# A recurrent, attention and expert kernel: the value product makes its own sum row, the gates move from VectorE to ScalarE and GpSimd

## The edit

The normalised rows `nrm_a` get a 97th column per pair of sequences, with their sum over the steps (`hs` on VectorE); columns 93 to 95 stay zero. The value product reads all 97 columns, so its output has the sum row, and one copy takes rows 0 to 96 to `v1`. The steps `vs` (TensorE) and `vrow` (ScalarE) go; the factor four moves into the constant row of `pm`. The guard of the head norms (`rqk`) becomes a Relu with a bias on ScalarE, and the Ln behind it adds the bound back. The weights of the two best experts are finished by an Ln and an Exp on ScalarE and three small products and sums on GpSimd; the VectorE step `gate` goes. All five order lists are new, TensorE's with new banks.

```diff
-        four = sb("four", [TOUT, 1])
-        neps_col = sb("neps_col", [P, 1])
+        neps_neg = sb("neps_neg", [P, 1])
+        neps_big = sb("neps_big", [P, 1])
-        nrm = {s: sb(f"nrm_{s}", [P, COLS]) for s in "af"}
+        nrm_a = sb("nrm_a", [P, NPAIR, KROW + 1])
+        nrm_f = sb("nrm_f", [P, COLS])
+        oh1 = sb("oh1", [TOUT, GB, NX])
         ORDER = {
...
+                    g.memset(v1[KROW:KROW + 1, :, :, 0:1], float(TOUT)).then_inc(pads, 1)
...
                 if s == "split":
-                    need(g_, "dve ffn.gate")
+                    need(g_, "act ffn.topexp", "dve ffn.oh1")
+                    g.tensor_tensor(gate[:], oh1[:], st[:, 6, :, None].broadcast_to([TOUT, GB, NX]), ALU.mult).then_inc(me, 1)
+                    need(g_, "pool ffn.w1")
+                    g.tensor_tensor(gate_rest[:], oh0[:], gate[:], ALU.add).then_inc(me, 1)
+                    need(g_, "pool ffn.w", "act ffn.toprec")
+                    g.tensor_tensor(gate[:], gate_rest[:], st[:, 3, :, None].broadcast_to([TOUT, GB, NX]), ALU.mult).then_inc(me, 1)
+                    need(g_, "pool ffn.gate")
...
+                if s == "rqk":
+                    need(g, "pe att.n2")
+                    need(g, "pe att.nq", back=1)
+                    a.activation(qk_norm[:], out_of("att.n2", g)[:, 0, 0:COLS // 2], ACT.Relu, bias=neps_neg[:]).then_inc(me, 1)
                 if s == "lnorm":
-                    need(g, "dve att.rqk")
-                    a.activation(qk_norm[:], qk_norm[:], ACT.Ln, scale=2.0 ** 24).then_inc(me, 1)
+                    need(g, "act att.rqk")
+                    a.activation(qk_norm[:], qk_norm[:], ACT.Ln, scale=2.0 ** 24, bias=neps_big[:]).then_inc(me, 1)
                 if s == "v1":
-                    src = out_of("att.v", g)[0:TOUT, 0, :].rearrange("m (q h d) -> m q h d", q=NPAIR, d=HD)
-                    a.activation(v1[0:TOUT, :, :, 1:HD + 1], src, ACT.Copy).then_inc(me, 1)
-                if s == "vrow":
-                    need(g, "pe att.vs")
-                    for b in range(2):
-                        ins = a.activation(v1[KROW:KROW + 1, 2 * b:2 * b + 2, :, 0:HD + 1].rearrange("o q h d -> o (q h) d"),
...
+                    src = out_of("att.v", g)[0:KROW + 1, 0, :].rearrange("m (q h d) -> m q h d", q=NPAIR, d=HD)
+                    a.activation(v1[:, :, :, 1:HD + 1], src, ACT.Copy).then_inc(me, 1)
...
+                if s == "topln":
+                    need(g, "act ffn.topexp")
+                    need(g, "act ffn.toprec", back=1)
+                    a.activation(st[:, 2, :], st[:, 6, :], ACT.Ln, bias=1.0).then_inc(me, 1)
+                if s == "toprec":
+                    need(g, "act ffn.topln")
+                    need(g, "pool ffn.gate", back=1)
+                    a.activation(st[:, 3, :], st[:, 2, :], ACT.Exp, scale=-1.0).then_inc(me, 1)
...
                 if s == "v":
-                    need(g, "dve att.hn")
+                    need(g, "dve att.hs")
                     for q in range(NPAIR):
-                        ins = mm(o[0:TOUT, 0, q * P:(q + 1) * P], hn[:, q * TOUT:(q + 1) * TOUT], wv_bd[:],
+                        ins = mm(o[0:KROW + 1, 0, q * P:(q + 1) * P], nrm_a[:, q, :], wv_bd[:],
-                if s == "vs":
-                    need(g, "act att.v1")
-                    for b in range(2):
-                        r = KROW - 32 * b
-                        ins = mm(o[r:r + 1, 0, 0:4 * H * (HD + 1)], four[:],
-                                 v1[0:TOUT, 2 * b:2 * b + 2, :, 0:HD + 1].rearrange("m q h d -> m (q h) d"),
                 if s[0] == "y":
-                    need(g, "act att.vrow", f"act att.pm{q}0", f"act att.pm{q}1")
+                    need(g, "act att.v1", f"act att.pm{q}0", f"act att.pm{q}1")
...
-                    v.memset(t_[KROW:KROW + 1], 1.0).then_inc(made, 1)
+                    v.memset(t_[KROW:KROW + 1], 4.0).then_inc(made, 1)
+            v.memset(nrm_a[:, :, TOUT:KROW], 0.0).then_inc(made, 1)
...
-                if s == "rqk":
-                    need(g, "pe att.n2")
-                    need(g, "pe att.nq", back=1)
-                    ts(qk_norm[:], out_of("att.n2", g)[:, 0, 0:COLS // 2], neps_col[:, 0:1], None, ALU.max).then_inc(me, 1)
+                if s == "hs":
+                    need(g, "dve att.hn")
+                    v.tensor_reduce(nrm_a[:, :, KROW], nrm_a[:, :, 0:TOUT], AX_X, ALU.add).then_inc(me, 1)
...
-                if s == "gate":
-                    need(g, "act ffn.topexp")
-                    need(g, "pool ffn.lo", back=1)
-                    step(ts(rsum, st[:, 6], 1.0, None, ALU.add), "den")
-                    step(v.reciprocal(st[:, 1], rsum), "r0")
-                    step(tt(key, key, spread(st[:, 6]), ALU.mult), "w1")
-                    step(tt(key, oh0[:], key, ALU.add), "w")
-                    tt(gate[:], key, spread(st[:, 1]), ALU.mult).then_inc(me, 1)
```

More of the change, by code:

```diff
@@ L175, in audio_tower @@
         h_mid = [sb(f"h_mid{i}", [P, COLS]) for i in range(2)]
-        nrm = {s: sb(f"nrm_{s}", [P, COLS]) for s in "af"}
+        KROW = 96
+        HEAD = HD + 1
+        nrm_a = sb("nrm_a", [P, NPAIR, KROW + 1])
+        nrm_f = sb("nrm_f", [P, COLS])
         cen_sq = {s: sb(f"cen_sq_{s}", [P, COLS]) for s in "af"}
@@ L182, in audio_tower @@
         q_exp = sb("q_exp", [P, NPAIR, 4, TOUT])
-        KROW = 96
-        HEAD = HD + 1
         v1 = sb("v1", [KROW + 1, NPAIR, 2 * H, 32])
@@ L562, in audio_tower @@
                  for j, n, r in (("cen", 2, f"act {w}.sq"), ("var", 1, f"act {w}.lnv"), ("rs", 2, f"dve {w}.hn"))}
-        JOBS |= {"att.qk": (2, "act att.qkb"), "att.n2": (1, "dve att.rqk"), "att.nq": (2, "dve att.hat"), "att.v": (1, "act att.v1"),
-                 "att.vs": (1, "act att.vrow"), "att.nrow": (1, "act att.nln"), "att.proj": (1, "dve att.mid"),
-                 "ffn.rh": (2, "act ffn.rh"), "ffn.lg": (1, "dve ffn.gate"), "ffn.gT": (1, "act ffn.gateT"),
+        JOBS |= {"att.qk": (2, "act att.qkb"), "att.n2": (1, "act att.rqk"), "att.nq": (2, "dve att.hat"), "att.v": (1, "act att.v1"),
+                 "att.nrow": (1, "act att.nln"), "att.proj": (1, "dve att.mid"),
+                 "ffn.rh": (2, "act ffn.rh"), "ffn.lg": (1, "dve ffn.top"), "ffn.gT": (1, "act ffn.gateT"),
                  "ffn.o": (1, "dve ffn.fin"), "ffn.oT": (1, "act ffn.out")}
@@ L576, in audio_tower @@
                  "dve ffn.top": ["sum", "rsum", "key0", "kmax0", "oh0", "rest", "m1", "eq1", "key1", "kmax1", "oh1", "diff"],
-                 "dve ffn.gate": ["den", "r0", "w1", "w", "gate"],
-                 "pool ffn.split": ["hi", "mid", "rest", "lo"]}
+                 "pool ffn.split": ["w1", "w", "gate", "hi", "mid", "rest", "lo"]}
         PARTS |= {f"pool {u}.three": ["left", "mid", "three"] for u in UNITS}
@@ L584, in audio_tower @@
         NORM_STEPS = ["pe cen", "act sq", "pe var", "act lnv", "act rstd", "pe rs", "dve hn"]
-        ATT_STEPS = NORM_STEPS + ["pe qk", "act qkb", "act qksq", "pe n2", "dve rqk", "act lnorm",
-                                  "act rnorm", "pe nq", "dve hat", "pe v", "act v1", "pe vs", "act vrow", "pool qe"]
+        ATT_STEPS = NORM_STEPS + ["pe qk", "act qkb", "act qksq", "pe n2", "act rqk", "act lnorm",
+                                  "act rnorm", "pe nq", "dve hat", "dve hs", "pe v", "act v1", "pool qe"]
         for q_ in range(4):
@@ L590, in audio_tower @@
         FFN_STEPS = NORM_STEPS + ["pe rh", "act rh", "pe lg", "dve route1", "act prexp", "dve top",
-                                  "act topexp", "dve gate", "pool split", "pe gT", "act gateT"]
+                                  "act topexp", "act topln", "act toprec", "pool split", "pe gT", "act gateT"]
         for k_ in range(NEP):
@@ L865, in prepare @@
                     pool.wait_ge(pads, 2)
+                    g.memset(v1[KROW:KROW + 1, :, :, 0:1], float(TOUT)).then_inc(pads, 1)
+                    pool.wait_ge(pads, 3)
                     g.memset(v1[0:TOUT, :, :, 0:1], 1.0).then_inc(me, 1)
@@ L1036, in attention @@
                     need(g, *(f"pe att.y{q}" for q in range(4)), back=1)
-                    src = out_of("att.v", g)[0:TOUT, 0, :].rearrange("m (q h d) -> m q h d", q=NPAIR, d=HD)
-                    a.activation(v1[0:TOUT, :, :, 1:HD + 1], src, ACT.Copy).then_inc(me, 1)
-                if s == "vrow":
-                    need(g, "pe att.vs")
-                    for b in range(2):
-                        ins = a.activation(v1[KROW:KROW + 1, 2 * b:2 * b + 2, :, 0:HD + 1].rearrange("o q h d -> o (q h) d"),
-                                           out_of("att.vs", g)[KROW - 32 * b:KROW - 32 * b + 1, 0, 0:4 * H * (HD + 1)].rearrange(
-                                               "o (h d) -> o h d", d=HD + 1), ACT.Copy)
-                    ins.then_inc(me, 1)
+                    src = out_of("att.v", g)[0:KROW + 1, 0, :].rearrange("m (q h d) -> m q h d", q=NPAIR, d=HD)
```

(64 more changed lines are left out.)

## The computation

```python
h = ssm_layers(x)                      # 3 layers, 375 -> 187 -> 93 steps
h = h + attn(layernorm(h), ...)
h = h + ffn(layernorm(h), ...)

# attn (H = 8 heads of D = 8)
v1 = concatenate([ones, v], axis=-1)
qn = normalize(q) * (scale * temperature); kn = normalize(k) * scale   # t / max(norm, 1e-12)
vN = v1 / N
vsum = sum(vN, axis=-2)[:, :, None, :]
y = 0.5 * einsum(qn, qn, kn, kn, vN) + scale**2 * einsum(qn, kn, vN) + scale**4 * vsum
out = (y[..., 1:] / y[..., :1]) @ Wproj.T + bproj

# ffn (6 experts, the best 2 of a softmax)
top_w, top_i = top_k(softmax(relu(f @ w1 + b1) @ w2 + b2), 2)
routing_weights = softmax(top_w)       # 1/(1+e) and e/(1+e), e = exp(p1 - p0)
combined = sum(expert_out[top_i] * routing_weights)
```

## Where the time went without the edit

| what | value |
|---|---|
| median of three runs | 657.79 us |
| the profiled execution, its time and its span | 659.24 us, 657.5 us |
| TensorE busy (matmul) | 582.7 us, 89% of the span |
| VectorE busy | 553.2 us, 84% |
| ScalarE busy | 531.6 us, 81% |
| GpSimd busy | 410.6 us, 62% |
| chain that ended last | TensorE 54%, ScalarE 16%, VectorE 10%, GpSimd 7%, issue 5% |
| granted TensorE clock, 33 to 66 and 66 to 100 us | 0.69, 0.70 |
| granted TensorE clock, 100 to 600 us | 1.00 |

### Its profile

One profiled execution on the slowest core, in us unless ns is written; L12 is line 12 of the kernel. 1 busy time (PEld: TensorE's weight loads), 2 busy tenths in 40 slices (PEclk: granted clock), 3 DMA queues, 4 the chain that ended last, 5 costly groups with the idle time before them and its releaser, 6 DMA issues.

```text
span 657.5 us, 22993 instructions
## 1 busy us (share of the span) xinstructions
PE 582.7 (89%) x9595; PEld 308.3 (47%) x9595; DVE 553.2 (84%) x1097; ACT 531.6 (81%) x1028; POOL 410.6 (62%) x500
## 2 busy tenths in 40 slices
PE   2756787999999999999999999999999999999973
PEld 2223344545555455455445545454545455654431
DVE  5988889999989899989998989999899987764550
ACT  0435659999899898999898989989999889888651
POOL 7767889787667686767576766677676745322000
PEclk9966759999999999999999999999999999999995
DMA  4332221322031122112302122221111010000001
GB/s 94 66 81 59 66 53 37 83 51 49 8 72 37 44 61 66 37 46 51 73 20 50 35 48 55 46 58 37 43 37 44 2 27 13 18 12 14 2 13 28
DMA packets 77575, 28.53 MB, mean 43 GB/s; under 512 B 69271, under 2 KB 77463, under 8 KB 77463
## 3 DMA queue, kind: packets, MB, share of 16 engines
q1 hardware_dynamic: 71290, 25.92, 17.2%
q10 hardware_dynamic: 6173, 1.05, 0.9%
HBM read 13.25 MB, written 3.05 MB: 25 GB/s over the span
## 4 chain that ended last, share of the span: by engine, by line
PE 54%; ACT 16%; DVE 10%; POOL 7%; issue 5%; DMA 1%; SPq 0%; POOLq 0%; ACTq 0%; DVEq 0%
PE ring L1259 8%; PE ring L1347 5%; PE ring L1360 5%; PE ring L1455 4%; PE ring L1245 3%; PE ring L1426 3%; PE ring L1435 3%; ACT pm L1050 3%; PE ring L1234 2%; PE ring L1406 2%; DVE ring L1706 2%; PE ring L1328 2%; PE ring L1214 2%; PE ring L1302 2%; ACT hid L1085 2%
## 5 line engine op out<-in xcount | busy, mean ns | idle before, releaser
L1050 ACT ACTIVATE pm<-ring,two_col 93x744 f32<-93x744 f32 x128 | 107.3, 872 | 8.7 <-PE ring L1347 7.4
L1347 PE MATMUL ring<-q_exp,qk 32*93 32x372 f32 x512 | 56.5, 507 | 5.7 <-POOL q_exp L907 1.3
L907 POOL TENSOR_TENSOR q_exp<-qk,mask_q 128x1488 f32<-128x1488 f32 x16 | 42.9, 2683 | 25.3 <-DVE qk L1761 22.6
L1085 ACT ACTIVATE hid<-ring,b_col 128x372 f32<-128x372 f32 x96 | 49.3, 567 | 6.8 <-PE ring L1435 6.5
L1817 DVE TENSOR_TENSOR hidw<-hid,ring 128x744 f32<-128x744 f32 x48 | 44.3, 923 | 11.2 <-ACT hid L1092 5.6
L1360 PE MATMUL ring<-pm,v 97*32 97x93 f32 x2048 | 53.3, 245 | 0.1
L1360 PEld LDWEIGHTS ring<-pm,v 97*32 97x32 f32 x2048 | 42.2, 110 | 15.0 <-ACT pm L1050 3.4
L1092 ACT ACTIVATE hid<-ring,b_col 128x744 f32<-128x744 f32 x48 | 42.2, 878 | 5.9 <-PE ring L1426 3.3
L892 POOL TENSOR_TENSOR base_C<-base_C,carry_C 128x744 f32<-128x744 f32 x16 | 28.5, 1778 | 28.9 <-DVE carry_C L1715 19.0
L1426 PE MATMUL ring<-hid,w 64*64 64x372 f32 x384 | 40.0, 486 | 3.9 <-ACT hid L1085 2.7
L1435 PE MATMUL ring<-nrm_f,w 64*64 64x372 f32 x384 | 40.3, 488 | 0.7 <-DVE gate L1812 0.3
(11 more groups left out here) (368 smaller groups left out, 1802.3 us busy)
## 6 DMA issues: line engine op xcount, KB each, us to landing
xin_A<-in_x_dram SPq DMA_DIRECT2D x62, 93.0 KB
xin_B<-in_x_dram SPq DMA_DIRECT2D x62, 93.0 KB
x_A<-x_A SPq DMA_DIRECT2D x32, 93.0 KB, 2.5
x_B<-x_B SPq DMA_DIRECT2D x32, 93.0 KB, 2.2
x_C<-x_C SPq DMA_DIRECT2D x32, 93.0 KB, 2.2
out_dram<-osb SPq DMA_DIRECT2D x15, 186.0 KB
x_D<-x_D SPq DMA_DIRECT2D x32, 46.5 KB, 2.0
w<-in_L_ffn_expert_w_dram SPq DMA_DIRECT2D x6, 48.0 KB
```

Of the source, the lines that this page charges most:

```text
L907: g.tensor_tensor(q_exp[:], qk[:, 0, :].rearrange("p (q t) -> p q t", q=NPAIR)[:, :, None, :].broadcast_to(wide), mask_q[:, None, :, None] ...
L1050: a.activation(pm[q % 2][h][0:TOUT].rearrange("m a j n -> m a (j n)"), out_of(f"att.s{q}{h}", g)[0:TOUT, :, 0:COLS], ACT.Square, bias=two_ ...
L1085: ins = a.activation(hid1[:, h], out_of(f"ffn.h1_{k}", g)[:, h, 0:COLS], ACT.Relu, bias=b1_col[:, h, k:k + 1])
L1347: ins = mm(o[h][0:TOUT, b, 0:COLS], qk[r:r + 32, 1, q * TOUT:(q + 1) * TOUT], q_exp[r:r + 32, q].rearrange("p j n -> p (j n)"), start=True ...
```

## Expected

TensorE, busy 95.42 us of 100, was taken to bound the steady part, with ScalarE and VectorE close behind. Of 10.7 us leaving it, about 8 us were to count, giving 649.5 us, between 642.5 and 656.5.

## Timing with the edit

Faster: a run takes 1.6% less time than it did.

The changed kernel took 647.17 us, median of four runs (646.60 to 648.01), against 657.66 us (656.01 to 660.49) of the kernel before: a ratio of 0.9835, 95% interval 0.981 to 0.9859, that is 10.5 us less. The profiled execution took 646.6 us, with a span of 644.8 us against 657.5.

What follows compares the result with a forecast made beforehand.

Steps and rivals of the forecast that it cites:

- Only work that leaves TensorE's list shortens this part: Steady part, 300 to 400 us: TensorE, busy 95.42 of 100, bounds; only work off its list surely shortens it.
- 10.7 us leave the bounding engine, about 8 us of it count: Whole kernel: 64 sum matmuls, 10.7 us, leave TensorE; about 8 us gained, giving 649.5 us.
- 13 us of stalls at the gate transpose: New order lists: late GpSimd weights stall TensorE, 0.8 us a group, giving 662 us; chance of over 0.5% slower 0.07.
- The discount from 10.7 to 8 us: Filling and emptying have other waits, and engines behind TensorE are nearly as full, so about 8 us count.
- The balance of the engines: Work per engine: TensorE loses 10.7 us, ScalarE about 1, VectorE some 13; GpSimd takes on an estimated 15.
- VectorE ends 13 us lighter: VectorE loses the guard, 6.5 us, and five small steps, 16 us; the new sum adds 9 us.
- the end about equal: Emptying end: weights pass through two engines instead of one; that chain stays about equal.

Runs made afterwards that it cites:

- the value part alone: Kernel before, old lists, with only the 97th sum column and one copy, no sum matmuls or row copies; guard and gates stay on VectorE: 662.28 us, ratio 1.0053.

## Review

### Why the prediction was right in its time, and where its reasoning missed

The kernel went from 657.7 to 647.2 us; forecast were 649.5 us, between 642.5 and 656.5, with a gain of 8 us where 10.5 were measured.

**The main cause, as measured.** ("Old lists" are the order lists of the kernel before, with only the steps of the change put in or struck; "new lists" are those of the changed kernel.) The gain comes from the matmuls and row copies of the value sums (10.7 us on TensorE, 13.9 us on ScalarE) together with order lists that fit the lighter work, and from neither alone, as far as these lists go. With the new lists, the two matmuls put back as dead work made the kernel 10.4 us slower, 657.6 us, and the two row copies put back alone made it 10.5 us slower, 657.7 us; either eats the whole gain. With the old lists, the same work taken away without adding any (the sum row left out) gave 657.7 us, a ratio of 1.0000, and all parts of the change took 669.3 us. The new lists with both loads put back as dead work took 664.4 us, slower than the old kernel, though ScalarE also kept the moved guard and gate steps there (535.8 us busy against 531.6 before). So the old lists turned the freed time into waits, and the new lists brought no gain while this work stood in them. What the moved guard and the moved gate weights are worth in the new lists was not tried.

**"Only work that leaves TensorE's list shortens this part": the half on TensorE held, the word "only" failed.** The forecast put TensorE at 95 us busy of 100 as the bound and took ScalarE, at 91, to be behind it. The 10.7 us of matmuls were worth 10.4 us in the final lists, so that term was right. But row copies put back on ScalarE, 11.2 us by their durations, cost 10.5 us. They did so by way of TensorE: ScalarE's idle time between 100 and 600 us stayed (45.0 and 43.7 us), and TensorE's rose from 23.6 to 31.8 us. Its matmuls waited 4.3 us for the copy of the values, behind the load, where they had not waited for it without the load. The steps that waited read nothing of the values; they waited for the PSUM bank which that copy frees. How much of the cost hangs on this place of the load was not tested. The Trainium skill, "Perfetto Trace Analysis", Identifying the Most-Contended Engine, has the engine with the highest occupancy optimized first, and says that TensorE's matmul busy share is not a good measure of how close it is to its roofline. Here the busy shares, 96% and 90%, did not tell the worth of work on the two engines apart: 10.4 and 10.5 us for loads of like size.

**The sum, "10.7 us leave the bounding engine, about 8 us of it count": a missing step.** It counted the work that leaves and left out what makes this time usable. The forecast took the new order lists only as a risk, 13 us of stalls at the gate transpose. They were the condition of the gain: 22.1 us lie between the same instructions in the old lists (669.3 us, edited by hand) and in the new (647.2 us). The stalls hardly came: TensorE's weight loads waited 2.7 us for the split gates from 100 to 600 us, and not at all before. The discount from 10.7 to 8 us was also laid on the wrong part: filling and end, which were to take from the gain, gave 3.8 us of the 12.7 between the profiled spans, and the middle gave 8.9 us over 15 group distances, where 0.67 us a group makes 10.0. So the number 8 does not follow from the argument given for it. It came out near because, with the new lists, almost all of TensorE's share does count; that the lists would be good enough for this was taken for granted, and to this extent the hit is luck.

**The balance of the engines: three of four sizes came close.** TensorE lost 10.5 us of busy time (forecast 10.7), VectorE 12.6 us (forecast 13), GpSimd gained 12.9 us (forecast 15, with no row given for it). ScalarE was forecast about 1 us lighter and came out 6.6 us lighter, 531.6 to 525.0 us, though the durations of its groups say otherwise: the row copies of 13.9 us went, the guard (6.6) and the Ln and the Exp of the gates (3.2 each) came, and the Ln of the norms rose from 5.7 to 7.2, which adds up to 0.6 us more. The durations overlap on an engine, so they don't add up to its busy time: all of ScalarE's make some 595 us before, where it is busy 531.6 us. What came is where this shows: the value part alone, in the old lists, left ScalarE busy 518.6 us, and the steps of the guard and the gates with their some 15 us of durations brought it to 525.0 us in the new lists.

**"VectorE ends 13 us lighter".** The forecast gave this no time, and all three parts in the old lists, with a VectorE 11 us lighter than before and a time 11 us longer, show that it does not by itself make the kernel faster; ScalarE and GpSimd took over its work there, so its own worth is not separated. Work added to VectorE does cost: with the old lists the sum over the steps, 8.5 us, was worth 4.5 us (662.3 against 657.7 us). What the lighter VectorE is worth in the new lists wasn't tried.

**Filling and end.** The forecast had the end about equal. It gave 2.9 us of the 12.7 between the two profiled spans, and 1.9 of them are the last group's output matmuls, which took 3.94 us at the lower clock before. Filling gave 0.9 us, though the granted clock from 33 to 66 us rose from 0.69 to 0.90. A higher mean clock is no rival for the whole: the kernels with the new lists and dead work put back had 0.962 to 0.994 against 0.954 to 0.971 before, and were no faster than before.

**What stays open.** Which of the five lists, or TensorE's new banks, does the fitting wasn't separated, and no fresh lists for the old work, or for the value part alone, were tried. The dead loads stood at one place each, on the way of the values. So the runs show that these new lists, with loads of the old size in them, are worse than the old lists with the old work, and not that no lists could be better.

### What to carry to other kernels

- In a kernel whose engines walk fixed lists, work taken away from even the busiest engine can be worth nothing until the lists are made anew: here 10.7 us less on TensorE and some 13 us less on ScalarE gave 0.0% in the old lists, and the whole change gave 1.6% with new ones. A minimal edit of the old lists that shows no gain or a loss is therefore no reason to drop an idea of this kind before new lists were tried.
- When engines hand tiles back and forth and two of them are at 90% and 96%, price both as limits: put a known load back on each and see how much of it returns. Loads that return nearly in full on both and nearly add up together (10.4, 10.5 and 17.2 us here) point to a chain through both. Then look which engine's idle time grew: here the load on ScalarE grew TensorE's, by waits for a PSUM bank. A load tests its place in the list along with its engine.
- Added work was felt at once here (8.5 us on VectorE cost 4.5 us, 10.7 on TensorE 10.4), removed work only with a new order. Count the two separately.

### What the runs showed that was not expected

- Dead work that nothing reads cost nearly its full length, where it stood ahead of the value product or of the value copy: 10.4 us for 10.7 us of matmuls, 10.5 us for 11.2 us of copies.
- The copies of 1x288 elements took 395 ns into a plain row and 435 ns in the kernel before, where they went into a row with a stride between heads.
- Weight loads of 97 columns instead of 93 cost nothing that counts: 281 against 279 ns for the product, and 164 against 161 ns for the load.
